# VectorE takes the first addition of a pair's odd groups

**Profiler page.** The page is one execution under the profiler, slowest core; times in us unless marked ns, Lnnn a source line. Parts: engine busy times, 40 slices in busy tenths (PEclk is TensorE's granted clock), DMA queues, the critical chain, the costliest instruction groups (busy, mean ns, idle before and its releaser), DMA issues. The chain is left out here.

```text
span 2029.2 us, 35234 instructions
## 1 busy us (share of the span) xinstructions
PE 1982.9 (98%) x8576; PEld 1559.3 (77%) x8576; DVE 1728.0 (85%) x6001; ACT 1558.3 (77%) x5388; POOL 1722.6 (85%) x1441
## 2 busy tenths in 40 slices
PE   3999999999999999999999999999999999999997
PEld 2777777777777777777777777777777777777776
DVE  4888888888888889888888888898888888888887
ACT  3777777777777777777777777787777777777886
POOL 1989888888888898888988888888889988888876
PEclk8999999999999999999999999999999999999999
DMA  7101111101111001111011111011110111110100
GB/s 193 38 15 28 40 40 38 36 7 40 40 40 38 21 23 40 40 40 36 5 40 40 40 37 27 17 40 39 40 38 8 36 39 40 38 31 12 40 2 2
DMA packets 52289, 71.13 MB, mean 35 GB/s; under 512 B 16354, under 2 KB 22099, under 8 KB 52083
## 3 DMA queue, kind: packets, MB, share of 16 engines
q1 hardware_dynamic: 52082, 68.89, 14.3%
HBM read 67.30 MB, written 1.57 MB: 34 GB/s over the span
## 5 line engine op out<-in xcount | busy, mean ns | idle before, releaser
L337 ACT ACTIVATE products<-inner,xrow 128x128 f32<-128x128 f32 x4992 | 1419.0, 373 | 402.3 <-PE inner L614 380.2
L493 DVE SCALAR_TENSOR_TENSOR part<-inner,xrow,part 128x128 f32<-128x128 f32 x4608 | 1311.1, 345 | 203.8 <-PE inner L614 193.1
L612 PE MATMUL inner<-wh,ph 128*128 128x512 f32 (+1 forms) x2560 | 1100.1, 430 | 8.4 <-DVE pl L424 3.9
L245 POOL TENSOR_TENSOR wide<-wide,products 128x512 f32<-128x512 f32 (+1 forms) x768 | 946.3, 1247 | 100.4 <-ACT products L337 92.8
L613 PE MATMUL inner<-wl,ph 128*128 128x512 f32 (+1 forms) x2560 | 990.5, 387 | 0.0
L614 PE MATMUL inner<-wh,pl 128*128 128x512 f32 (+1 forms) x2560 | 989.5, 387 | 0.0
L612 PEld LDWEIGHTS inner<-wh,ph 128*128 128x128 f32 x2560 | 481.7, 188 | 161.1 <-DVE part L493 59.4
L613 PEld LDWEIGHTS inner<-wl,ph 128*128 128x128 f32 x2560 | 482.7, 189 | 127.9 <-issue 52.2
L614 PEld LDWEIGHTS inner<-wh,pl 128*128 128x128 f32 x2560 | 481.2, 188 | 93.6
L245 POOL TENSOR_TENSOR wide<-products 128x512 f32<-128x512 f32 x256 | 327.6, 1296 | 145.7 <-ACT products L337 143.3
L232 POOL TENSOR_TENSOR x<-x,xa 117x512 f32<-117x512 f32 (+1 forms) x220 | 283.1, 1306 | 41.6 <-DMA x<-x 41.6
(11 more groups left out here) (33 smaller groups left out, 549.1 us busy)
## 6 DMA issues: line engine op xcount, KB each, us to landing
x<-x SPq DMA_DIRECT2D x64, 546.0 KB
x<-x SPq DMA_DIRECT2D x32, 468.0 KB
xa<-x SPq DMA_DIRECT2D x32, 234.0 KB
ws<-w SPq DMA_DIRECT2D x8, 512.0 KB, 15.2
xrow<-xr SPq DMA_DIRECT2D x32, 78.0 KB, 1.9
out<-outb SPq DMA_DIRECT2D x96, 16.0 KB, 1.4
ws<-w SPq DMA_DIRECT2D x2, 448.0 KB, 14.8
w0s<-w0a SPq DMA_DIRECT2D x1, 351.0 KB
```

The source lines that it names most:

```text
L245: nc.gpsimd.tensor_tensor(sum_, before, products[:, (pair * GROUPS + g) % PRODUCT_SLOTS, cols], ALU.add).then_inc(adds, 1)
L337: ins = nc.scalar.activation(products[:, num % PRODUCT_SLOTS, cols], inner[POOL][num % ACT_SLOTS][:, cols], ACT.Copy, scale=xrow[i % 2][:, ...
L493: ins = nc.vector.scalar_tensor_tensor(to, source, scalar, sum_, ALU.mult, ALU.add)
L612: nc.tensor.matmul(to, ph[k][:, rows], high, start=True, stop=False)
```

**Starting point.**

| | before |
|---|---|
| median of 3 runs | 2029.74 us (2028.98 to 2031.09) |
| profiled execution | 2030.97 us, span 2029.2 us |
| TensorE busy | 1982.9 us (98%) |
| VectorE busy | 1728.0 us (85%) |
| ScalarE busy | 1558.3 us (77%) |
| GpSimd busy | 1722.6 us (85%) |
| mean granted TensorE clock | 0.996 of full speed |
| waits of TensorE's weight loads for VectorE's multiply-adds (L493) | 59.4 us, in 212 waits |
| waits of TensorE and its weight loads for ScalarE's products (L337) | 1.1 us |

**Reference program.**

```python
prev = x                                             # [1024, 39, 16]
for k in range(3):
    h = prev.shape[1]                                # 39, then 128, 128
    z = jnp.einsum('bmd,bhd->bdmh', x, prev).reshape(b, D, m * h)
    t = jnp.einsum('bdc,co->bdo', z, ws[k]) + bs[k]
    t = jnp.transpose(t, (0, 2, 1))
    norm = jnp.sqrt(jnp.sum(t * t, axis=(-2, -1), keepdims=True))
    t = t / norm
    logit.append(t)
    prev = t
return jnp.sum(jnp.concatenate(logit, axis=1), axis=-1)
```

**Modification.** The first addition of the odd groups (group 1 plus group 3) is VectorE's. ScalarE scales group 3 in place, in its PSUM bank, and not into a slot of `products`; VectorE adds that bank and group 1's slot into `wide`, after the multiply-add of field 17. TensorE's use of that bank for group 5 waits for this addition. GpSimd has seven additions and a merge in each pair instead of eight and a merge. `wide` has two copies, by the pair's parity, and the first additions wait for the merge of two pairs back instead of the last one.

```diff
--- before.py
+++ after.py
@@ -22,7 +22,9 @@
 PAIRS = 4
 TURNS = PAIRS * GROUPS
 MACS = PAIRS * FIELDS
-ADDS = GROUPS - 2
+IN_PLACE = 3
+ADD_ORDER = [g for g in range(2, GROUPS) if g != IN_PLACE]
+ADDS = len(ADD_ORDER)
 PRODUCT_SLOTS = 8
 Z0_FIRST = 4
 
@@ -37,7 +39,7 @@
 OUTPUT_AT = {2: 14, 1: 38}
 
 
-PARTS_AT, MERGE_AT = 1, 12
+PARTS_AT, MERGE_AT, FIRST_ADD_AT = 1, 12, 17
 SCALE_AT = 20
 LOW1_AT = {62: 0, 104: 1}
 SUM_AT = {2: 30, 0: 106, 1: 115}
@@ -72,7 +74,7 @@
         u2 = sb("u2", [128, ROWS])
         sq = sb("sq", [128, ROWS])
         part = sb("part", [128, 2, 2, UNITS])
-        wide = sb("wide", [128, 2, ROWS])
+        wide = sb("wide", [128, 2, 2, ROWS])
         merged = sb("merged", [128, 2, ROWS])
         total = [sb(f"total{e}", [128, UNITS]) for e in (DVE, POOL)]
         identity = sb("identity", [128, 128])
@@ -118,6 +120,7 @@
         macs = sem("macs")
         products_ready = sem("products_ready")
         adds = sem("adds")
+        first_adds = sem("first_adds")
         merged_ready = sem("merged_ready")
         total_ready = [sem("total_dve"), sem("total_pool")]
         turned = sem("turned")
@@ -138,6 +141,9 @@
         out12_ready = sem("out12_ready")
         out_stored = [sem(f"out_stored{k}") for k in range(3)]
 
+        def added(pair, g):
+            return pair * ADDS + ADD_ORDER.index(g) + 1
+
         def wait(eng, s, value):
             if value > 0:
                 eng.wait_ge(s, value)
@@ -232,15 +238,19 @@
                 nc.gpsimd.tensor_tensor(x0[0:p, j, :], x0[0:p, j, :], xa[0:p, :], ALU.mult).then_inc(done, 1)
 
             def add_group(i, v, g):
+
                 pair = i * PAIRS + v
                 pool.wait_ge(products_ready, pair * GROUPS + g + 1)
                 cols = slice(0, WIDTH[g] * UNITS)
-                sum_ = wide[:, g % 2, cols]
-                if g < 4:
-                    wait(pool, merged_ready, pair)
-                    before = products[:, (pair * GROUPS + g - 2) % PRODUCT_SLOTS, cols]
+                sum_ = wide[:, pair % 2, g % 2, cols]
+                if g == 2:
+                    wait(pool, merged_ready, pair - 1)
+                    before = products[:, (pair * GROUPS) % PRODUCT_SLOTS, cols]
                 else:
-                    pool.wait_ge(adds, pair * ADDS + g - 3)
+                    if g - 2 == IN_PLACE:
+                        pool.wait_ge(first_adds, pair + 1)
+                    else:
+                        pool.wait_ge(adds, added(pair, g - 2))
                     before = sum_
                 nc.gpsimd.tensor_tensor(sum_, before, products[:, (pair * GROUPS + g) % PRODUCT_SLOTS, cols], ALU.add
                                         ).then_inc(adds, 1)
@@ -253,8 +263,8 @@
                 pair = i * PAIRS + v
                 pool.wait_ge(adds, (pair + 1) * ADDS)
                 wait(pool, total_ready[POOL], pair - 1)
-                nc.gpsimd.tensor_tensor(merged[:, pair % 2, :].rearrange("p (o t) -> p t o", t=GROUP), by_fields(wide[:, 0, :]),
-                                        by_fields(wide[:, 1, :]), ALU.add
+                nc.gpsimd.tensor_tensor(merged[:, pair % 2, :].rearrange("p (o t) -> p t o", t=GROUP), by_fields(wide[:, pair % 2, 0, :]),
+                                        by_fields(wide[:, pair % 2, 1, :]), ALU.add
                                         ).then_inc(merged_ready, 1)
 
             def output(layer, i):
@@ -280,7 +290,7 @@
                             output(2, i - 1)
                         if n == OUTPUT_AT[1]:
                             output(1, i)
-                        if g >= 2:
+                        if g in ADD_ORDER:
                             add_group(i, v, g)
                     merge(i, v)
             output(2, TILES - 1)
@@ -330,12 +340,17 @@
                     act.wait_ge(xrow_loaded[i % 2], (i // 2 + 1) * 16)
                 act.wait_ge(inner_ready[POOL], num + 1)
                 pair, pg = divmod(num - PRODUCT_SLOTS, GROUPS)
-                wait(act, adds, pair * ADDS + (pg if pg < 2 else pg - 2) + 1)
+                if g != IN_PLACE and pair >= 0:
+                    if pg == 1:
+                        act.wait_ge(first_adds, pair + 1)
+                    elif pg != IN_PLACE:
+                        act.wait_ge(adds, added(pair, max(pg, 2)))
                 for t in range(WIDTH[g]):
                     cols = slice(t * UNITS, (t + 1) * UNITS)
                     m = g * GROUP + t
-                    ins = nc.scalar.activation(products[:, num % PRODUCT_SLOTS, cols],
-                                               inner[POOL][num % ACT_SLOTS][:, cols],
+                    source = inner[POOL][num % ACT_SLOTS][:, cols]
+                    to = source if g == IN_PLACE else products[:, num % PRODUCT_SLOTS, cols]
+                    ins = nc.scalar.activation(to, source,
                                                ACT.Copy, scale=xrow[i % 2][:, 2 * h + 1, m:m + 1])
                 ins.then_inc(products_ready, 1)
 
@@ -502,6 +517,15 @@
                 nc.vector.tensor_tensor(total[DVE][:], bank_of(i, v, GROUPS - 1)[:, t * UNITS:(t + 1) * UNITS],
                                         part[:, pair % 2, 0, :], ALU.add).then_inc(total_ready[DVE], 1)
 
+            def first_add(i, v):
+
+                pair = i * PAIRS + v
+                num = pair * GROUPS + IN_PLACE
+                dve.wait_ge(products_ready, num + 1)
+                wait(dve, merged_ready, pair - 1)
+                nc.vector.tensor_tensor(wide[:, pair % 2, 1, :], inner[POOL][num % ACT_SLOTS][:],
+                                        products[:, (num - 2) % PRODUCT_SLOTS, :], ALU.add).then_inc(first_adds, 1)
+
             def merge_groups(i, v):
                 pair = i * PAIRS + v
                 dve.wait_ge(merged_ready, pair + 1)
@@ -512,6 +536,8 @@
             def between(i, n):
                 v, m = divmod(n, FIELDS)
                 before = divmod(i * PAIRS + v - 1, PAIRS)
+                if m == FIRST_ADD_AT:
+                    first_add(i, v)
                 if m == PARTS_AT and before[0] >= 0:
                     add_parts(*before)
                 if m == MERGE_AT and before[0] >= 0:
@@ -585,7 +611,11 @@
             def bank_free(e, num):
 
                 if e == POOL:
-                    wait(pe, products_ready, num - ACT_SLOTS + 1)
+                    pair, g = divmod(num - ACT_SLOTS, GROUPS)
+                    if g == IN_PLACE:
+                        wait(pe, first_adds, pair + 1)
+                    else:
+                        wait(pe, products_ready, num - ACT_SLOTS + 1)
                     return
                 pair, g = divmod(num - DVE_SLOTS, GROUPS)
                 if g == GROUPS - 1:
```

**Predicted.** The prediction took TensorE to bound the kernel. Waits of 1.15 and 0.35 us less 0.25 us gave 1.25 us a tile, 40 us in 32 tiles, so 2070 us, with a range of 2048 to 2086.

**Effect.** Slower: a run takes 2.3% more time than it did.

The changed kernel takes 2076.62 us (median of 4 runs, 2075.9 to 2076.99), the kernel before 2029.97 us on the same chip: a ratio of 1.023, 95% interval 1.0216 to 1.0244. That is slower by 46.7 us. The spans of the profiled executions are 2074.1 and 2029.2 us, 44.9 us apart. The granted TensorE clock is 0.996 in both.

What follows compares the result with a forecast made beforehand.

Steps and rivals of the forecast that it cites:

- What bounds the kernel: Whole kernel: TensorE bounds it, busy 1982.9 of 2029.2 us, with nearly all of the rest start-up.
- the 128 additions that GpSimd loses: GpSimd's order: taking these additions away is worth almost nothing by itself, as TensorE waits about 2 us for GpSimd and ScalarE.
- The wait in pair 3: Group 5 of pair 3: TensorE waits about 1.15 us for group 3's bank, until VectorE's addition ends near 1090.5.
- The wait in pair 1: Group 5 of pair 1: the addition ends near 1120.15 against TensorE's start at 1119.79, another 0.35 us.
- Pairs 0 and 2: Between groups 4 and 5 there, a layer-0 product of about 0.9 us hides the wait for the bank.
- What was to be got back: Later in pair 3: the longer wait swallows the 0.25 us that TensorE loses there, so 0.25 us is subtracted.
- the added 0.6 us per pair otherwise falls into idle gaps: VectorE's order: apart from the bank waits, its added 0.6 us per pair falls into its idle gaps.
- The sum of 1.25 us a tile: TensorE, per tile: 1.15 - 0.25 + 0.35 = 1.25 us, times 32 tiles is 40 us.
- The strongest way to the other side: VectorE reaches field 17 earlier in most tiles, the bank is free in time: 2030 us; chance of within 0.2%: 0.07.
- The rival cause: VectorE, rival set for the experiments: its added work costs the time, wherever it stands and whatever bank it holds; no chance given.

**Why the prediction was right.**

**The main cause.** (A tile of 512 rows is worked in four pairs, 0 to 3, each in ten groups of up to four fields.) The kernel went from 2029.97 to 2076.62 us because TensorE, which is never idle for long, now waits for a PSUM bank of the ScalarE half until VectorE has made its addition: 1.17 us in pair 3 and 0.37 us in pair 1 of a tile, and the trace has 66 such waits in the 32 tiles. With the same addition made at the same place but from an SBUF slot, so that the bank is free once ScalarE has scaled it, the kernel took 2048.6 us. With VectorE's column sum of layer 0 also moved behind the multiply-adds that free the next contested bank, it took 2031.0 us, with VectorE 78.5 us busier than before. That it comes out at the time of before is owed to the move: made in the kernel before, it might save some 11 us there (an estimate from the stop of 0.25 us and its restart of 0.11 us in 32 tiles; no run shows it).

**What bounds the kernel.** The prediction put it at TensorE, and the 128 additions that GpSimd loses at nothing. Right: GpSimd's busy time fell by 154 us and the kernel got slower, and the kernel with the same additions on VectorE but without the new and longer waits for banks was no faster than the one before (ratio 1.0003). One reading is loose: the rest of TensorE's time is not start-up alone. Of the 46 us in which it isn't busy, 31 us lie in the first 52 us and 11 us in the last 29 us, and neither end bears on the sum.

**The wait in pair 3.** Forecast 1.15 us, from the end of the multiply-add of field 17, a price of 0.69 us for the addition and TensorE's start of group 5; measured 1.17 us, with the addition at 0.68 us.

**The wait in pair 1.** Forecast 0.35 us, measured 0.37 us.

**Pairs 0 and 2.** Forecast as hidden by the layer-0 product between groups 4 and 5. The timelines show no wait there, and the trace counts 66 waits in 32 tiles. The margin is small. With the addition two fields later the matmuls still waited 66 times, but the weight loads 127 times instead of 66, and group 5 of these pairs got the slow restart of 0.11 us.

**What was to be got back.** The prediction took off 0.25 us for a wait at group 8 of pair 3 that the longer one swallows. That wait is gone in the changed kernel. It is not gone for free: where group 3 went to an SBUF slot and VectorE kept its work, it grew to 0.85 us, and that made the 19 us that stayed at 2048.6 us. So the statement that the added 0.6 us per pair otherwise falls into idle gaps holds for the changed kernel only because TensorE's stop ahead of it gave VectorE the time.

**The step that was mis-sized.** The sum of 1.25 us a tile left out the restart. After a stop TensorE's second matmul starts 0.34 us behind the first instead of 0.23, so each stop costs 0.11 us over the wait itself. Two stops are added and one is removed; with that and the measured waits the sum is 1.40 us a tile, 44.8 us in all, against 44.9 us between the two spans. The forecast was 40 us, 2070 us in place of 2076.6.

**The strongest way to the other side** was that VectorE reaches field 17 earlier in most tiles than in the one read. It did not: the waits come about twice in every tile.

**The rival cause**, that VectorE's added work itself costs the time, falls: with equal work the time was 2054.3 us with the addition after field 15, 2076.6 us after field 17 and 2129.2 us after field 19. The work costs time only where it stands ahead of a bank that TensorE is about to need: with group 3 in an SBUF slot, moving another 0.6 us operation behind such a bank took the time from 2048.6 to 2031.0 us, with VectorE's work the same.

**What to carry to other kernels.**

When the bounding engine writes into a few buffers, an operation that another engine makes on such a buffer has two prices: its own time, and how late it stands in that engine's fixed order against the moment at which the buffer is wanted again. The second is read from two timelines, the end of the instruction ahead of it and the bounding engine's start on that buffer, once for each kind of place in the loop. Idle share (VectorE had 15% before the change) says nothing about it. An engine that is partly idle over a tile can be late for one buffer, and moving one 0.6 us operation behind the release was worth 18 us in 32 tiles here.

**What the runs showed of the hardware that was not expected.**

With both inputs in SBUF, VectorE's addition of 128x512 elements took 0.68 us at the median but up to 1.68 us; with one input in PSUM none of 128 took over 0.692 us. In the kernel with group 3 in an SBUF slot, one of the long ones, in VectorE's timeline and in GpSimd's:

```profile
1111.81 1.13 DVE L526 TENSOR_TENSOR wide<-products 128x512 f32<-128x512 f32 x1
```

```profile
1108.61 3.78 POOL L238 TENSOR_TENSOR x<-x,xa 117x512 f32<-117x512 f32 x3
1112.36 1.74 POOL L255 TENSOR_TENSOR wide<-products 128x512 f32<-128x512 f32 x1
```

VectorE's addition starts while GpSimd's multiplication runs until 1112.39, and is 0.45 us long over its usual time; GpSimd's next addition starts inside it and takes 1.74 us where the changed kernel shows 1.29 us at the median. Both are long by the same 0.45 us. The Trainium skill, "SBUF — State Buffer", section "Who interferes with whom", states that a VectorE instruction with two SBUF inputs contends with a GpSimd instruction that reads SBUF, and one with at most one, outside its 2-port performance modes, does not. The trace agrees, at 0.45 us on each side here, and with none of the 128 additions long where one input is in PSUM. Over the run the mean of an addition was 799 ns against 681 ns, 15 us of VectorE's time; 32 of the 128 took over 0.75 us.

TensorE's slow restart is the other: 0.34 us from the first to the second matmul after each wait for a bank, at a granted clock of 0.996, against 0.23 us in the steady stream. It also comes where the matmul itself is on time and only its weight load had to wait for the bank.
